# Four graph layers on one core: destination rows by slot in both attention levels, and a pair sum and late loads moved in the relational stage

**Profile.** The page is one execution under the profiler, slowest core; times in us unless marked ns, Lnnn a source line. Parts: engine busy times, 40 slices in busy tenths (PEclk is TensorE's granted clock), DMA queues, the critical chain, the costliest instruction groups (busy, mean ns, idle before and its releaser), DMA issues. The chain is left out here.

```text
span 4456.7 us, 71159 instructions
## 1 busy us (share of the span) xinstructions
PE 3621.1 (81%) x19260; PEld 2529.8 (57%) x19260; DVE 3095.8 (69%) x7957; ACT 2381.4 (53%) x5443; POOL 3109.4 (70%) x2831
## 2 busy tenths in 40 slices
PE   3999999999976887788887999675655657399996
PEld 2777788888853554455554555454334445255553
DVE  4888899999956998577774333454654345299996
ACT  2887788888845776455653222343333334144443
POOL 3777777777747886777775542776767777567776
PEclk9999999999988999899998999777887667699998
DMA  2666665555533332344445663564536444444443
GB/s 64 167 201 179 192 189 193 192 196 201 191 131 98 114 111 88 117 148 142 149 140 193 192 186 123 186 211 152 152 119 192 141 140 149 135 85 84 88 86 39
DMA packets 354535, 652.30 MB, mean 146 GB/s; under 512 B 76958, under 2 KB 134867, under 8 KB 354364
## 3 DMA queue, kind: packets, MB, share of 16 engines
q1 hardware_dynamic: 204316, 429.90, 29.6%
q0 software_dynamic: 98208, 126.26, 14.1%
q10 hardware_dynamic: 51840, 94.39, 5.7%
HBM read 293.55 MB, written 359.48 MB: 147 GB/s over the span
## 5 line engine op out<-in xcount | busy, mean ns | idle before, releaser
L1354 POOL DMA_INDIRECT sage_rows<-table,kept_src_rows x392 | 382.7, 976 | 283.7 <-issue 111.0
L1354 POOL DMA_INDIRECT gcn_rows<-table,kept_src_rows x392 | 391.0, 997 | 138.6 <-issue 119.1
L2025 POOL DMA_INDIRECT out_x<-relational_total,relational_add_row x196 | 326.3, 1665 | 79.6 <-issue 58.8
L703 PE MATMUL dense_bank<-dense_w_lr,dense_g_f 128*128 128x128 f32 (+1 forms) x3136 | 369.0, 276 | 12.4 <-ACT dense_g_f L774 8.1
L703 PEld LDWEIGHTS dense_bank<-dense_w_lr,dense_g_f 128*128 128x128 f32 (+1 forms) x3136 | 359.9, 193 | 14.9 <-ACT dense_g_f L774 9.1
L2103 ACT ACTIVATE relational_weighed<-relational_low,relational_coef 128x128 f32<-128x128 f32 x784 | 218.3, 375 | 196.3 <-PE relational_low L2066 196.3
L319 ACT ACTIVATE dense_h<-dense_xr,dense_norm_shift,dense_norm_scale 128x128 f32<-128x128 f32 (+1 forms) x784 | 311.2, 481 | 1.1 <-DVE dense_norm_shift L296 1.1
L1383 DVE TENSOR_TENSOR_SCAN sage_sums<-run_mask,sage_sums,sage_bank 128x512 f32<-128x512 f32 (+1 forms) x98 | 125.4, 1279 | 225.1 <-PE sage_bank L336 221.5
L900 POOL DMA_INDIRECT row_of_node<-kept_slot_rows,kept_put_rows x196 | 194.8, 994 | 107.0 <-DVE dense_rate_b L833 57.2
L336 PE MATMUL gcn_bank<-gcn_ident,gcn_rows 128*128 128x128 f32 x392 | 81.3, 344 | 229.9 <-DVE gcn_rows L1371 229.9
L273 DVE BATCH_NORM_STATS2 dense_norm_stats<-dense_xr 128x6 f32<-128x128 f32 x1176 | 241.7, 278 | 18.3 <-issue 16.6
(11 more groups left out here) (289 smaller groups left out, 10557.6 us busy)
## 6 DMA issues: line engine op xcount, KB each, us to landing
table<-dense_h SPq DMA_DIRECT2D x144, 512.0 KB
table<-dense_tab SPq DMA_DIRECT2D x144, 512.0 KB
attend_x_row<-slots_x_rows SPq DMA_DIRECT2D x98, 256.0 KB, 3.6
table<-attend_row SPq DMA_DIRECT2D x98, 256.0 KB
sage_x_f<-slots_x_f SPq DMA_DIRECT2D x98, 256.0 KB, 3.4
table<-sage_row ACTq DMA_DIRECT2D x98, 256.0 KB
slots_x_f<-sage_next_x ACTq DMA_DIRECT2D x98, 256.0 KB
gcn_own<-table SPq DMA_DIRECT2D x98, 256.0 KB, 2.9
```

The lines of the kernel that those rows point to most:

```text
L703: ins = pe.matmul(bank[u][:wd, j, :], g[:, j, :wd], w_lr[:, c, side * D:(side + 1) * D], start=(c == 0), stop=(c == 1))
L1354: pl.indirect_dma_start(self.rows[u][:, t, :], None, self.table, bass.IndirectOffsetOnAxis(ap=self.idx[:, self.ph.down(i, u), t:t + 1], ax ...
L2025: pl.indirect_dma_start(out, bass.IndirectOffsetOnAxis(ap=add_row[u][:, t:t + 1], axis=0), total[u][:, t, :], None, compute_op=ALU.add).th ...
```

**Old kernel.**

- median of three runs: 4469.79 us (4465.73, 4469.79, 4478.58)
- profiled execution: time, span: 4458.79 us, 4456.7 us
- busy of that span: PE 81%, DVE 69%, ACT 53%, POOL 70%
- mean granted clock of PE: 0.905 of full speed
- attention level 0, level 1, relations: about 1340 to 1777, 1781 to 2390, 3809 to 4457 us

**Reference program.**

```python
edge_index = jnp.stack([src, dst])                       # sorted by dst
h = jnp.maximum(_layernorm(x), 0.0)
x = x + attention(relu(attention(h)))                    # two levels, each: softmax over the edges into a node
h = jnp.maximum(_layernorm(x), 0.0);  x = x + sage(h)    # two levels of neighbour means
h = jnp.maximum(_layernorm(x), 0.0);  x = x + gcn(h)     # two levels of normalised sums
h = jnp.maximum(_layernorm(x), 0.0);  x = x + relational(h)

def _transformer_conv(x, src, dst, ...):                 # one level of attention
    q, k, v = x @ qw + qb, x @ kw + kb, x @ vw + vb      # in 4 heads
    logits = einsum('ehd,ehd->eh', q[dst], k[src]) / sqrt(Dh)
    e = exp(logits - segment_max(logits, dst)[dst])
    alpha = e / (segment_sum(e, dst)[dst] + 1e-16)
    return segment_sum(v[src] * alpha, dst) + x @ sw + sb

def _L3_gnn_ref(x, ...):                                 # relational, 16 relations of 8 bases
    out = x @ w_self.T
    for r in range(16):
        msg = msg + where(edge_type == r, x[dst] @ weights[r], 0)
    return out.at[src].add(msg)
```

**Change tried.**

**Level 0.** `row` becomes four ACT instructions, each of 128 columns and scaled by `head`, so the table for level 1 holds zeros at slots that are no head. **Level 1.** The four gathers `gd0`-`gd3` go. SP loads the group's 512 table rows by slot (`dl`) and the mask that says "same run as the slot before" (`mk`); PE turns the rows as before, and in place of ACT's copy `evD` DVE spreads each head's features over its run with one scan (`xs`), begun from `carry`, a column per group that holds the features of the head whose run reaches into it. For that column there is one more gather at the stage's start, one transpose and one copy, and two small DVE instructions in `run_structure`. `diff` of level 1 goes from DVE to POOL. The table of places of level 1 is new throughout. **Relations.** `pa` goes from POOL to DVE, in front of its other two additions. The 17 late loads go from ACT to SP, behind the first `rows` load of each chain (4, 4, 4 and 5 of them), and the scatters wait for them in twos.

```diff
@@ run_structure @@
+            dve.memset(kept["carry_rows"][:, :], 0).then_inc(carry_set, 1)
...
+            dve.tensor_copy(kept["carry_rows"][0:NG, :], head_row[:, 0:1]).then_inc(carry_set, 1)
@@ ATTEND_PLACES[1] @@
-    {"span": 7, "gs0": 12, "gs1": 32, "gs2": 62, "gs3": 65, "evS": 105, "gd0": 129, "turnS": 139, "gd1": 156,
...
+    {"span": 7, "gs0": 0, "gs1": 4, "gs2": 24, "gs3": 49, "mk": 56, "mask": 57, "dl": 58, "x": 91, "turnS": 203,
...
@@ attend: SP @@
+                elif k == place.get("dl"):
+                    sp.wait_ge(*turned[u].before(i))
...
+                    sp.dma_start(flat(dst[u][:, :, :]), table_rows(s["table"][level], g)).then_inc(dst_in[u].sem, 16)
+                elif k == place.get("mk"):
+                    sp.wait_ge(*spread_ready[u].before(i))
...
+                    sp.dma_start(same[u][:, :], over_partitions(s["same_mask"][bass.ds(g * GROUP, GROUP)])
+                                 ).then_inc(same_in[u].sem, 16)
...
@@ attend: POOL @@
+            if not first:
+                pl.indirect_dma_start(carry_rows[:, :], None, s["table"][level],
+                                      bass.IndirectOffsetOnAxis(ap=kept["carry_rows"][:, 0:1], axis=0)
+                                      ).then_inc(carry_in, 16)
-                elif k in dsts:
-                    t = dsts.index(k)
-                    pl.indirect_dma_start(
-                        dst[u][:, t, :], None, s["table"][level],
-                        bass.IndirectOffsetOnAxis(ap=dst_idx[:, ph.down(i, u), t:t + 1], axis=0)
-                    ).then_inc(dst_in[u].sem, 16)
-                elif k == place.get("diff"):
+                elif k == place["diff"]:
...
@@ attend: PE @@
+            if not first:
+                pe.wait_ge(carry_in, 16)
+                pe.transpose(bank[-1][1][:, 0, :], carry_rows[:, :], ident[:, :]).then_inc(carry_set, 1)
...
                 elif k == place["q"]:
                     pe.wait_ge(*ends_ready[u].done(i))
+                    if not first:
+                        pe.wait_ge(*spread_ready[u].at(i))
...
@@ attend: ACT @@
-                    act.activation(flat(row[u][:, :, :]), flat(mixed[u][:, :, :]), ACT.Relu
-                                   ).then_inc(row_ready[u].sem, 1)
...
+                    for t in range(T):
+                        ins = act.activation(row[u][:, t, :], mixed[u][:, t, :], ACT.Relu,
+                                             scale=head[:, bass.ds(ph.down(i, u) * T + t, 1)])
+                    ins.then_inc(row_ready[u].sem, 1)
@@ attend: DVE @@
+                if k == place.get("xs"):
+                    dve.wait_ge(*turned[u].at(i, 2))
+                    dve.wait_ge(*same_in[u].at(i))
+                    dve.wait_ge(*skip_mm[u].before(i))
...
+                    dve.tensor_tensor_scan(out=flat(dst_f[u][:, :, :]), data0=same[u][:, :], data1=flat(b[:, :, :]),
+                                           initial=carry[:, bass.ds(ph.down(i, u), 1)], op0=ALU.mult, op1=ALU.add
+                                           ).then_inc(spread_ready[u].sem, 1)
-                    if not first:
-                        dve.wait_ge(*above_ready[u].at(i))
-                        dve.tensor_tensor(ahead[u][:, :], logit[u][:, 0:GROUP], above[u][:, :], ALU.subtract
-                                          ).then_inc(ahead_ready[u].sem, 1)
@@ relations: SP, behind the load of rows @@
+                    if isinstance(i, int) and i == 1:
+                        for late in range(u * LATE_GROUPS // CHAINS, (u + 1) * LATE_GROUPS // CHAINS):
+                            sp.dma_start(flat(late_row[late][:, :, :]), group_of(s["out_rows"], late)
+                                         ).then_inc(late_in[late // 2], 16)
@@ relations: POOL @@
-                if k == place["pa"]:
-                    pl.wait_ge(*scaled[u].done(i))
-                    pl.tensor_tensor(flat(weighed[u][1][:, :, :]), flat(weighed[u][1][:, :, :]),
-                                     flat(weighed[u][2][:, :, :]), ALU.add).then_inc(pair_ready[u].sem, 1)
...
@@ relations: ACT @@
-            for g in range(LATE_GROUPS):
-                act.dma_start(flat(late_row[g][:, :, :]), group_of(s["out_rows"], g)).then_inc(late_in[g // T], 16)
@@ relations: DVE @@
                 elif k == place["fin"]:
+                    dve.tensor_tensor(flat(weighed[u][1][:, :, :]), flat(weighed[u][1][:, :, :]),
+                                      flat(weighed[u][2][:, :, :]), ALU.add).then_inc(pair_ready[u].sem, 1)
                     dve.wait_ge(*high_added[u].at(i, 4 * T))
```

50 lines of the change are left out of this document (34 added, 16 removed).

**Outcome.** The kernel now needs 1.4% less time.

The changed kernel takes 4405.83 us (median of three, 4403.24 to 4414.11) against 4469.79: a ratio of 0.9858, 95% interval 0.9827 to 0.9889, that is 64 us less (50 to 77). 4375 was predicted, 95 less, with a range of 4340 to 4415. A second measurement, further down, gave 4412.92 and 0.9872. The direction and the range held; a third of the gain is missing.

What follows compares the result with a forecast made beforehand. DVE was taken to bound level 0, POOL level 1, PE and DVE relations. Level 1's -86 and relations' -6 made -92 us; the median less 92 is 4378, stated as 4375, range 4340 to 4415.

Steps and rivals of the forecast that it cites:

- Level 1's bound and base: Attention level 1: POOL's list is no longer the longest; DVE runs level 0's 8.15 us a group plus a 1.19 scan.
- The stall: Level 1: DVE waits before `xs` for PE's `turnD`, which stands behind `lg`; 0.50 us a group, bounds 0 and 0.58.
- Level 1's size: Level 1: the period falls from 11.80 to 9.84 us a group, 86 us less over 44 steps.
- Level 0 and the port: Level 0's four-piece `row` costs 0 (carried 0 to 8 us); in level 1 nothing charged for POOL and DVE sharing a port.
- the rival of the port: Level 1: POOL's `root` misses the gap before scan `tot` and waits for its end; 55 us more, 4430; chance 0.08.
- that of the clock: Level 1: PE stays at a clock of 0.93, so a group takes 10.4 us; 4400; chance 0.12.
- Relations, the start: Before `adr` of group 4: the 41.20 us wait goes, one of 20 to 24 comes; 17 us less (10 to 21).
- Relations, the steady part: Relational stage: the pair sum on DVE adds 0.55 us a group (0 to 0.69), 24 us more over 44 groups.
- Relations, the end: End of relational stage: POOL's adds, 9.9 us a group against 11.6, catch up; 13 us less (0 to 13).
- my -6: Relational stage in total: -17 + 24 - 13 = -6 us, bounds -34 to +20.
- The sum for the profile, 4367: Whole kernel: the profiled execution of 4458.79 us less 92 gives 4367.
- the one for the median, 4378: Whole kernel: the median of the three runs before the change, less 92, gives 4378 us; stated as 4375.

**Why the prediction was right, and where not.**

- **Level 1's bound and base: right.** POOL stopped being the limit, the list of level 0 plus one scan is what DVE runs, the waits of the earlier trace rows vanished, the clock rose to 1.00, L302 was not held. Without the stall a group takes 9.34, as 8.15 + 1.19 predicts.
- **The stall: right in mechanism, its size in part luck.** It cost 0.39 to 0.44 us of the 0.50. That the written-out steps came out at 9.84 to the digit is luck: they also hold 0.14 us of a semaphore instruction between `turnD` and `xs` that the sum does not have.
- **Level 1's size: 74 instead of 86.** The term that is missing from the sum is the register work for the start column, 0.30 us a group in the loop. I had taken the scan's price from a row of relations, whose scan has no such column, and DVE's path from a list that leaves register instructions out.
- **Level 0 and the port: right at nothing.** `row` cost 0; the rival of the port did not come, nor that of the clock.
- **Relations, the start: right in mechanism and size.** First scatter 7.2 us behind the load (7.3 predicted), a wait of 21.7 before `adr` of group 4 (20 to 24), 20 us less up to there against SP's first load (17).
- **Relations, the steady part: right.** 11.66 against 11.08 us between `fin` of groups 12 and 40: 0.58 a group, 0.55 predicted.
- **Relations, the end: the step that failed.** I took 13 us back from "POOL was behind" and "with 9.9 against 11.6 it catches up". Before, POOL was not behind: it waited for ACT at `pa`, ahead of the adds. After, the adds take 9.9 only where their landing meets no loads; on SP's burst they take 11.6 and don't catch up. Of five profiles with this very stage one caught up, the first: that it shows -3.7, near my -6, is luck. From SP's first load of rows to the end it took 634.2 us; the other four took 648.6 to 651.7, where four profiles with the old stage took 640.0 to 640.9. So the stage is usually 8 to 12 us longer, not 6 shorter.
- **The base.** The sum was made against a profiled execution of 4458.79 whose dense stage was the quickest of thirteen; later runs of the kernel before had medians of 4470 to 4475. The sum for the profile, 4367, and the one for the median, 4378, were 36 and 28 us short. In the profile that is 20 of the dense stage, 12 of the register work, 2 of the relational stage and 2 of the start and drain of level 1. For the median there is no trace. If the dense stage's chance cancels there and the relational stage was in its usual state, 12 of the register work, 14 to 18 of the relational stage and 2 would make 28 to 32; that is an estimate and not shown.

**What to carry to other kernels.**

Where an instruction's operand depends on a loop counter, look at where its address is worked out: here that stood behind a wait on the path, cost 0.30 us in each turn, and the profile booked it under the wait; a copy to a fixed place by an engine off the path took most of it away. A queue that is quick enough on average need not catch up: look at what goes out at the same phase of each period, and try spreading loads by the order in which their buffers come free. Before you call an engine overloaded because its work is late, look at what it waits for: here it was idle before `pa`. Compare the same stretch in several profiles of kernels that share it, before a difference in it is put down to the change.

**What the runs showed of the hardware.**

The scan `xs`, whose start column is addressed by the loop counter, began 0.37 to 0.54 us after the end of `turnD` in the loop and 0.18 after it in the groups written out, where the address is a constant. POOL's wait for the landing of an indirect add was 2.5 us without other transfers and mostly 4 to 5 when 672 KB of loads (256, 32, 128 and 256) were issued within 2 us beside it. The dense stage, the same but for two small instructions ahead of it, ended up to 26 us earlier or later from one profile to another (1388 to 1414 us to the start of level 0), by idle times of DVE that no semaphore ends and beside each of which a packet of the queue `instruction` moved. A scan of DVE with two SBUF inputs that began inside POOL's L305, which reads SBUF, took its usual 1.27 us each time.
